# The experts' first product as three fp32r products of high and low parts

## The diff under test

The weights c_fc and the transposed rows are each split into a high part, rounded to fp32r, and a low part, the rest. The first product becomes high x high + low x high + high x low, three fp32r matmuls into the same PSUM bank in place of one fp32 matmul. ScalarE writes the rows' high part (xeT) out of PSUM; VectorE subtracts it from PSUM (xe_low). VectorE splits the weights: the high parts of four experts at a time (cfc_high), the low part over the weights themselves (cfc_low). Four experts are split ahead of a stage, the others one by one within it. cfc_high and xe_low lie in the room of xn and xnT. Some semaphores of other stages are merged; the waits stay where they were but for one, which asks for all three memsets instead of two of them and another.

```diff
+        with ExitStack() as rows:
+            xn = sb("xn", [P, NT, D], F32, rows)
+            xnT = sb("xnT", [P, TOK], F32, rows)
+        cfc_high = sb("cfc_high", [P, NSPLIT, FF], F32R)
+        xe_low = sb("xe_low", [P, NT, D], F32R)[:, 0:2 * CAP // D, :].rearrange(...)
...
+            cfc_low = sb("cfc_low", [P, NE, FF], F32R, m)
-            xeT = sb("xeT", [P, 2, CAP], F32, m)
+            xeT = sb("xeT", [P, 2, CAP], F32R, m)
... ScalarE, experts(k)
+                def turned_high(e):
+                    act.wait_ge(xe_turned, k * NE + e + 1)
+                    copy(xeT[:, e % 2, :], flat(ps[:, 0:2, :])[:, 0:CAP]).then_inc(xe_high_ready, 1)
+
+                turned_high(0)
                 for e in range(NE):
... slot_w, then the four activations of the expert
+                    if e + 1 < NE:
+                        turned_high(e + 1)
... VectorE, experts(k)
                 def turned_in(e):
-                    dve.wait_ge(xe_turned, s + 1)
+                    dve.wait_ge(xe_high_ready, s + 1)
                     if s >= 2:
                         dve.wait_ge(h_mm, (s - 1) * NF)
-                    dve.tensor_copy(xeT[:, b, :], flat(ps[:, 0:2, :])[:, 0:CAP]).then_inc(xeT_ready, 1)
+                    dve.tensor_tensor(xe_low[:, b, :], flat(ps[:, 0:2, :])[:, 0:CAP],
+                                      xeT[:, b, :].bitcast(F32), ALU.subtract).then_inc(xeT_ready, 1)
+
+                def split_weights(e):
+                    s = k * NE + e
+                    if e >= NSPLIT:
+                        dve.wait_ge(h_mm, (s - NSPLIT + 1) * NF)
+                    dve.tensor_copy(cfc_high[:, e % NSPLIT, :], cfc_sb[:, e, :]).then_inc(cfc_split, 1)
+                    dve.wait_ge(cfc_split, 2 * s + 1)
+                    dve.tensor_tensor(cfc_low[:, e, :], cfc_sb[:, e, :],
+                                      cfc_high[:, e % NSPLIT, :].bitcast(F32),
+                                      ALU.subtract).then_inc(cfc_split, 1)
+
+                dve.wait_ge(cfc_in, 16 * (k + 1))
+                for e in range(NSPLIT):
+                    split_weights(e)
                 turned_in(0)
                 for e in range(NE):
                     if e + 1 < NE:
                         turned_in(e + 1)
+                    if e + NSPLIT < NE:
+                        split_weights(e + NSPLIT)
... TensorE, experts(k)
                 for e in range(NE):
-                    pe.wait_ge(xeT_ready, s + 1)
+                    pe.wait_ge(cfc_split, 2 * s + 2)
+                    pe.wait_ge(xe_high_ready, s + 1)
+                    high, low = cfc_high[:, e % NSPLIT, :], cfc_low[:, e, :]
+                    terms = ((high, xeT[:, b, :]), (low, xeT[:, b, :]), (high, xe_low[:, b, :]))
                     for f in range(NF):
                         if s * NF + f >= 2:
                             pe.wait_ge(h_ready, s * NF + f - 1)
-                        for a_ in range(2):
-                            ins = mm(ps[:, 2 + 2 * (f % 2) + a_, 0:HALF], cfc_sb[:, e, f * P:(f + 1) * P],
-                                     xeT[:, b, a_ * HALF:(a_ + 1) * HALF])
+                        for n, (w, rows) in enumerate(terms):
+                            if f == 0 and n == 2:
+                                pe.wait_ge(xeT_ready, s + 1)
+                            for a_ in range(2):
+                                ins = mm(ps[:, 2 + 2 * (f % 2) + a_, 0:HALF], w[:, f * P:(f + 1) * P],
+                                         rows[:, a_ * HALF:(a_ + 1) * HALF], start=n == 0, stop=n == 2)
                         ins.then_inc(h_mm, 1)
```

More of the change, by code:

```diff
@@ L37 @@
 N_LAST = 2
+NSPLIT = 4
 NE = 8
@@ L84, in program @@
         xres = sb("xres", [P, NT, D])
-        xn = sb("xn", [P, NT, D])
-        xnT = sb("xnT", [P, TOK])
+        with ExitStack() as rows:
+            xn = sb("xn", [P, NT, D], F32, rows)
+            xnT = sb("xnT", [P, TOK], F32, rows)
+        cfc_high = sb("cfc_high", [P, NSPLIT, FF], F32R)
+        xe_low = sb("xe_low", [P, NT, D], F32R)[:, 0:2 * CAP // D, :].rearrange("p (b i) d -> p b (i d)", b=2)
         ident = sb("ident", [P, P])
@@ L167, in program @@
             m = mb.enter_context(ExitStack())
-            cfc_sb = sb("cfc_sb", [P, NE, FF], F32, m)
+            with ExitStack() as w:
+                cfc_sb = sb("cfc_sb", [P, NE, FF], F32, w)
+            cfc_low = sb("cfc_low", [P, NE, FF], F32R, m)
             xe = sb("xe", [P, 2, NS, ROW], F32, m)
             y_to = sb("y_to", [P, 2, NS], I32, m)
-            xeT = sb("xeT", [P, 2, CAP], F32, m)
+            xeT = sb("xeT", [P, 2, CAP], F32R, m)
             hT = sb("hT", [P, 2, NF, CAP], F32, m)
@@ L230, in program @@
             sem(n) for n in ("xe_turned", "xeT_ready", "h_mm", "h_ready", "ye_mm", "ye_ready"))
+        xe_high_ready, cfc_split = sem("xe_high_ready"), sem("cfc_split")
         rows_made, ids_made, y_to_ready, share_ready = (
@@ L242, in program @@
         stk_in = [sem(f"stk_in{c}") for c in range(NB)]
-        pstk_ready, stk_ones, aug_made, bias_added = (
-            sem(n) for n in ("pstk_ready", "stk_ones", "aug_made", "bias_added"))
+        pstk_ready, ones_made, bias_added = (sem(n) for n in ("pstk_ready", "ones_made", "bias_added"))
         f_mm, f_exp, f_ready, kv_mm = (sem(n) for n in ("f_mm", "f_exp", "f_ready", "kv_mm"))
@@ L247, in program @@
             sem(n) for n in ("kv_copied", "kv_turned", "kvl_ready", "at_mm", "at_ready"))
-        at_turned, den_ready, rden_ready, att_ready, att_turned, attT_ready, o2_mm, xres_b = (
-            sem(n) for n in ("at_turned", "den_ready", "rden_ready", "att_ready", "att_turned",
-                             "attT_ready", "o2_mm", "xres_b"))
+        at_turned, den_step, att_ready, att_turned, attT_ready, o2_mm, xres_b = (
+            sem(n) for n in ("at_turned", "den_step", "att_ready", "att_turned", "attT_ready", "o2_mm", "xres_b"))
         stored = sem("stored")
@@ L535, in experts @@
                         pool.memset(vaug[:, :, :, (HD + 1) * a_ + HD:(HD + 1) * (a_ + 1)], 1.0)
[L536 to L541, removed]
+                    pool.memset(vaug[:, :, :, PAIR:32], 0.0).then_inc(ones_made, 1)
+                    pool.wait_ge(ones_made, 1)
+                    pool.memset(pstk[3 * GR:STK, :, :].bitcast(F32), 1.0).then_inc(ones_made, 1)
+                    pool.wait_ge(ones_made, 2)
+                    pool.memset(stk[3 * GR:STK, :, :, :].bitcast(F32), 1.0).then_inc(ones_made, 1)
+                    pool.wait_ge(ones_made, 3)
                 pool.wait_ge(y_clear, (k + 1) * 16 * LT // 4)
@@ L1185, in turned_in @@
                     s = k * NE + e
-                    dve.wait_ge(xe_turned, s + 1)
+                    dve.wait_ge(xe_high_ready, s + 1)
                     if s >= 2:
                         dve.wait_ge(h_mm, (s - 1) * NF)
-                    dve.tensor_copy(xeT[:, b, :], flat(ps[:, 0:2, :])[:, 0:CAP]).then_inc(xeT_ready, 1)
+                    dve.tensor_tensor(xe_low[:, b, :], flat(ps[:, 0:2, :])[:, 0:CAP],
[6 more added lines that the diff above has]
+                    dve.wait_ge(cfc_split, 2 * s + 1)
+                    dve.tensor_tensor(cfc_low[:, e, :], cfc_sb[:, e, :], cfc_high[:, e % NSPLIT, :].bitcast(F32),
+                                      ALU.subtract).then_inc(cfc_split, 1)
+                dve.wait_ge(cfc_in, 16 * (k + 1))
+                for e in range(NSPLIT):
+                    split_weights(e)
                 turned_in(0)
@@ L1288, in divide @@
                 pairs = rows[:, :, 0:PAIR].rearrange("p t (a e) -> p t a e", a=2)
[L1289 to L1292, removed]
+                dve.tensor_scalar(den[:, gp, :, :], pairs[:, :, :, HD], 1e-8, None, ALU.add).then_inc(den_step, 1)
+                dve.wait_ge(den_step, 2 * n + 1)
+                dve.reciprocal(rden[:, gp, :, :], den[:, gp, :, :]).then_inc(den_step, 1)
+                dve.wait_ge(den_step, 2 * n + 2)
                 for a_ in range(2):
@@ L1310, in _ @@
             dve.wait_ge(kv_turned, 1)
-            dve.wait_ge(aug_made, 1)
+            dve.wait_ge(ones_made, 1)
             heads = ps[:, 6, :].rearrange("p (q a g r) -> p q a g r", q=2, a=2, g=4)
@@ L1520, in experts @@
                 pe.wait_ge(cproj_in, 16)
-                pe.wait_ge(cfc_in, 16 * (k + 1))
                 for e in range(NE):
@@ L1728, in key_values @@
                 ins.then_inc(kv_mm, 1)
-            pe.wait_ge(stk_ones, 2)
-            pe.wait_ge(aug_made, 1)
+            pe.wait_ge(ones_made, 3)
             pe.wait_ge(pstklo_ready, 1)
```

## The program it belongs to

```python
T = 2048; N_EXP = 8; TOP_K = 2; cap = 640
logits = xt @ w_g                                   # the two best experts of each row
...
exp_batches = jnp.einsum('tec,td->ecd', sec_mask, xt)          # 8 x 640 x 128
h = jax.nn.gelu(jnp.einsum('ecd,edf->ecf', exp_batches, c_fc), approximate=False)   # f = 512
exp_out = jnp.einsum('ecf,efd->ecd', h, c_proj)
out = cb_weight.reshape(T, N_EXP * cap) @ exp_out.reshape(N_EXP * cap, d)
```

## The kernel as it stood

| what | value |
| --- | --- |
| time, median of 3 runs | 495.49 us (493.71 to 497.7) |
| span of the profiled execution | 505.8 us |
| PE busy | 434.7 us (86%) |
| PEld busy | 302.8 us (60%) |
| DVE busy | 299.7 us (59%) |
| ACT busy | 228.6 us (45%) |
| POOL busy | 257.2 us (51%) |
| chain that ended last, PE at the line of `mm` | 26% |

### Profiler output for the unedited kernel

The page is one execution under the profiler, slowest core; times in us unless marked ns, Lnnn a source line. Parts: engine busy times, 40 slices in busy tenths (PEclk is TensorE's granted clock), DMA queues, the critical chain, the costliest instruction groups (busy, mean ns, idle before and its releaser), DMA issues.

```text
span 505.8 us, 7932 instructions
## 1 busy us (share of the span) xinstructions
PE 434.7 (86%) x2766; PEld 302.8 (60%) x2766; DVE 299.7 (59%) x712; ACT 228.6 (45%) x351; POOL 257.2 (51%) x321
## 2 busy tenths in 40 slices
PE   7887695868778899999989999888966989999980
PEld 6534252425677778888965333335545967888860
DVE  4899899998520313215696999899954201211354
ACT  4867673433110352242167998876842013224220
POOL 5897785898648854565340000022546533455470
PEclk9999996978979999999999999999987899999996
DMA  5455473991342211225613434594011121221266
GB/s 136 141 196 209 143 256 98 330 280 38 75 163 68 74 60 55 78 58 192 189 42 95 99 95 101 143 277 154 28 37 43 38 79 42 63 76 55 73 228 209
DMA packets 50327, 60.87 MB, mean 120 GB/s; under 512 B 7152, under 2 KB 29296, under 8 KB 50288
## 3 DMA queue, kind: packets, MB, share of 16 engines
q1 hardware_dynamic: 42672, 47.50, 31.8%
q0 software_dynamic: 4608, 8.47, 5.2%
q10 hardware_dynamic: 3008, 4.40, 2.7%
HBM read 29.78 MB, written 25.31 MB: 109 GB/s over the span
## 4 chain that ended last, share of the span: by engine, by line
PE 30%; issue 20%; SPq 15%; DMA 6%; DVE 4%; POOL 1%; another core or an unknown queue 1%; ACT 1%; POOLq 0%; ACTq 0%; DVEq 0%
PE ps L1354 26%; SPq L390 12%; SPq L322 3%; PE ps L1510 2%; DMA chosen_y<-ye,y_to 2%; DMA last_got<-chosen_y 1%; DMA got<-chosen_y 1%; PE ps L1358 1%; POOL chosen_y L552 1%; DMA xe<-slots_x 1%; DVE xn L1249 1%; DMA slots_x<-rows_x,put_at 0%; DVE stats L1238 0%; DVE xres L1178 0%
## 5 line engine op out<-in xcount | busy, mean ns | idle before, releaser
L552 POOL DMA_INDIRECT chosen_y<-ye,y_to x80 | 78.8, 985 | 77.0 <-DVE ye L1224 56.1
L729 ACT ACTIVATE hT<-ps 128x640 f32<-128x640 f32 x64 | 45.1, 704 | 86.2 <-issue 53.3
L502 POOL DMA_INDIRECT slots_x<-rows_x,put_at x64 | 62.9, 982 | 41.3 <-issue 19.4
L1358 PE MATMUL ps<-ident 128*128 128x128 f32 x576 | 75.7, 293 | 5.6 <-POOL head_of L423 2.1
L1278 DVE SCALAR_TENSOR_TENSOR feat<-expo,ps 128x1024 f32<-128x1024 f32 x64 | 76.4, 1217 | 3.7 <-ACT expo L858 3.3
L858 ACT ACTIVATE expo<-ps,minus_one 128x1024 f32<-128x1024 f32 x64 | 70.4, 1116 | 12.9 <-PE ps L1354 9.0
L1358 PEld LDWEIGHTS ps<-ident 128*128 128x128 f32 x576 | 70.5, 152 | 8.5 <-issue 3.7
L1354 PE MATMUL ps<-cproj_sb,hT 128*128 128x128 f32 x640 | 74.6, 275 | 0.3
L1354 PEld LDWEIGHTS ps<-cproj_sb,hT 128*128 128x128 f32 x640 | 73.0, 192 | 0.9 <-issue 0.6
L1354 PE MATMUL ps<-xeT,cfc_sb 128*128 128x320 f32 x256 | 71.7, 433 | 2.1 <-DVE xeT L1189 2.1
L1189 DVE COPY xeT<-ps 128x640 f32<-128x640 f32 x16 | 13.2, 825 | 93.6 <-PE ps L1510 46.3
(11 more groups left out here) (230 smaller groups left out, 603.7 us busy)
## 6 DMA issues: line engine op xcount, KB each, us to landing
chosen_y<-empty_rows SPq DMA_DIRECT2D x32, 256.0 KB
decay<-k_rows SPq DMA_DIRECT2D x30, 256.0 KB, 5.4
stk<-part SPq DMA_DIRECT2D x96, 64.0 KB, 2.0
slots_x<-empty_rows SPq DMA_DIRECT2D x16, 325.0 KB, 6.3
xe<-slots_x SPq DMA_DIRECT2D x16, 325.0 KB
cfc_sb<-in_L_ffn_c_fc SPq DMA_DIRECT2D x2, 2048.0 KB
got<-chosen_y SPq DMA_DIRECT2D x8, 256.0 KB
got<-chosen_y ACTq DMA_DIRECT2D x8, 256.0 KB
```

The costliest lines, as they stand in the source:

```text
L502: pool.indirect_dma_start(out=slots_x[k], out_offset=bass.IndirectOffsetOnAxis(ap=put_at[:, c, kk, t:t + 1], axis=0), in_=rows_x[:, kk * N ...
L552: pool.indirect_dma_start(out=chosen_y[k], out_offset=bass.IndirectOffsetOnAxis(ap=y_to[:, b, i:i + 1], axis=0), in_=ye[:, b, i * D:(i + 1 ...
L729: act.activation(hT[:, b, f, :].rearrange("p (a n) -> p a n", a=2), ps[:, 2 + 2 * (f % 2):4 + 2 * (f % 2), 0:HALF], ACT.Gelu).then_inc(h_r ...
L1358: pe.transpose(ps[:, bank, 0:P], ident[:], ident[:])
```

## Forecast, written ahead of the run

The prediction took TensorE to bound the expert span: 17 us saved on the first product, less 2 for activation waits, 1 for stage starts and 1 for a stall, net 13. It forecast 482.5 us, range 477 to 489.

## On the chip

The edit saved 1.0% of the run time.

| | before | after |
| --- | --- | --- |
| median of the first comparison | 495.12 us (4 runs) | 490.11 us (4 runs) |
| ratio, 95% interval | | 0.990 (0.9864 to 0.9937) |
| median of a second comparison | 494.92 us (11 runs) | 490.85 us (6 runs) |
| ratio, 95% interval | | 0.9908 (0.9871 to 0.9944) |
| span of the profiled execution | 505.8 us; 492.2 us in a second trace | 487.4 us; 489.1 us in a second trace |

The account below looks back on a forecast made before the run.

Parts of the forecast that it names:

- The product: First product on TensorE: 24 fp32r matmuls of 0.133 us, 3.2 us instead of 4.27; 1.07 saved per expert, 17 over 16.
- The loads hide: First product on TensorE: an fp32r weight load can follow another after 0.11 us and hides behind a matmul's 0.133.
- The way to a slower kernel: First product: fp32r loads do not hide, 5.9 us per expert, 1.6 more than before, about 521 us; slower given 0.05.
- ScalarE's waits: F-blocks of the first product: a 0.70 us activation has 0.80; at worst 0.05 lost per block, 1 to 2 us in all.
- The start of a stage: Each stage begins with ScalarE's copy, then VectorE's subtraction in series, about 0.5 us each time.
- The stall in the fourth expert: Expert where VectorE also subtracts pstk: later low part and split add about 2 us; one stall near 1 us follows.
- The tail: Stretch behind the experts: claimed to be unchanged.
- The added copies and splits: ScalarE and VectorE: apart from the stage starts and one stall, the new work sits in their idle time.

## Afterwards

### Why the prediction had the right side and the wrong size

I had forecast 482.5 us, between 477 and 489, which is 13 less than before. The kernel took 490.1 and 490.9 in two comparisons, 4.5 to 5 us less (ratios 0.990 and 0.991). The main cause of the gain is that three fp32r products cost TensorE less than one fp32 product: with a wait for Gelu taken off, 0.59 us less per expert, of 9.32. The main cause of its small size is that an fp32r matmul of 320 columns takes 0.148 us and not 0.133, which is 5 of the 8 us that were missing. Two smaller ones are ScalarE's table loads at the start of a stage, 2.65 us, and a longer tail, 1.3 to 1.8 us; the forecast had neither. Every number of a single stretch below is from one or two traces.

- The product, the step that failed. The forecast was 24 matmuls of 0.133 us, 3.2 us in place of 4.27, so 1.07 saved per expert and 17 in all. The matmuls follow one another after 0.1476, 24 x 0.1476 = 3.54, and the old product is 16 passes of 0.269, 4.31. So 0.77 is saved, 12.3 over 16 experts: this term was 4.8 us too high. The number stood in the rows already. I took 0.16 us off a record of 0.39 for 512 columns and read the rest, 0.23, as one column per cycle, which is 0.213. The missing 0.02 is small beside a record and a tenth of a matmul. With 512 columns the runs measured 0.232, with 160 columns 0.112, with bf16 operands and 320 columns 0.136.
- The loads hide, as forecast. The way to a slower kernel was that a load of 0.11 us adds to every matmul. At 160 columns the whole distance was 0.112, and weights half as wide took only 0.002 off the 0.148.
- ScalarE's waits. I had put 0.05 per f-block at worst, 1 to 2 us in all. TensorE waits once in an expert, 0.17 us: 2.4 us over the 14 distances behind the first experts. This term was close. With Gelu cut to half the distance fell from 8.73 to 8.52 us; with two of the next expert's transposes moved into the wait it is 8.6.
- The start of a stage. I had forecast a loss of 0.5 us each for the copy and the subtraction in series, and missed ScalarE's tables. The new copy stood ahead of the Tanh, so Tanh's table load waited with it instead of running in 20 us of idle time, and Gelu's came behind it, 1.28 us each. The first expert took 7.12 us instead of 6.32 before, although its product is 0.77 shorter: the two starts give back 3.0 us, not 1. With the Tanh put first it took 5.80 and the kernel 485.6 us (ratio 0.9824). So the order cost 1.33 us at each of two stages, and the wait for Gelu 0.17; for the series that I had feared less than 0.1 us is left.
- The stall in the fourth expert. I had feared 1 us, from a load of xe held back by VectorE. In the changed kernel the three distances around it took 26.56 us (183.28 to 209.84) against 26.19 for undisturbed ones, 0.37 more, and 0.30 in the second trace. The mechanism is real, and it grows as the distances shrink. With bf16 parts (8.43 us an expert) it cost 0.9. SyncE's load waits for y_to, a small operation that stood behind the low part and the split on VectorE. With the Tanh put first and two transposes moved up, this loop cost 3.5 us over several experts of the first stage. With y_to put ahead of the low part and the split as well, the distances were even, 8.6 us, and the kernel took 483.7 us (ratio 0.9782).
- The tail. I had said that it is unchanged. From the last Gelu to the end it is 21.1 and 21.6 us in two traces against 19.8. A part is shown by the traces: where the scattered rows that are read back land late, VectorE, which adds them (a mix), waits for them and scales the last expert's rows 2.31 and 2.06 us behind the last Gelu instead of 1.28, and GpSimd's last scatter starts 8.95 and 8.29 us behind instead of 7.62. With the mixes moved behind the scaling it is 7.63. But in two kernels whose mixes had not been moved, the one with the Tanh put first and the one with all three new orders, VectorE did not wait there either, so the shorter stage does not force this wait. In the four traces with short stages in which the scatter is in time the tail is still 0.4 to 0.9 us longer than before; this lies behind the last scatter, and its cause stays open.

The account: 12.3 us of the product, less 2.4 of waits, less 3.0 at the two starts, less 0.3 of the stall, less 1.3 to 1.8 in the tail, is 4.8 to 5.3 us; measured were 4.5 to 5, with intervals from 2.8 to 6.7. It leaves out the stretch between the stages, 170.6 and 170.1 us in the two traces of the changed kernel against 169.8 in the second of before. The added copies and splits by themselves cost nothing in the middle of a stage: with all of them and the old fp32 product the distance stayed 9.32 us, and the kernel took 497.7 us (ratio 1.0064), all of the loss at the starts.

### What to carry to other kernels

Take the cost of a matmul from the distance between starts in a dense stretch, or from a record minus a fixed part taken from the same kernel, and keep the remainder as it is; do not round it to the ideal rate when it is to be multiplied by hundreds. When an operation is put ahead of an activation, look where the table loads stand and whether they still fall into idle time. Before anything is put ahead of a small operation in an engine's order, ask who waits for that one: here y_to released a load of 2.9 us, and its place in VectorE's order decided whether shorter distances were a gain.

### What I had not expected of the hardware

Over one column per cycle at 2.4 GHz, an fp32r matmul with its own weight load costs 0.014 us at 320 columns and 0.019 at 512; a bf16 matmul costs 0.003 at 320, and a pass of an fp32 matmul, at two cycles per column, 0.003 too. With weights of 64 columns the fp32r matmuls came to 0.145 us, where the other fp32r traces lie between 0.146 and 0.148. At 160 columns the distance was 0.112 us. The Trainium skill, TensorE: Matmul & The Clock Gate, section "LDWEIGHTS (loading the stationary operand)", gives P/1.2 ns for a load of P columns, an estimated 0.107 us for 128, near that floor. What makes the fp32r excess was not settled: the 4-byte stream at one column per cycle, or 4-byte weights read beside such a stream.
